# An audio tower on one Trainium2 core: casts of the experts' weights one tile sooner, and two low parts made elsewhere

## The chip, the core and the metric

The kernel runs on 1 core of one Trainium2 chip. The metric is the device time of one execution in microseconds, taken as the median of several runs. The core has five engines that run their own instruction queues in order and meet through semaphores: TensorE (PE, matmuls), VectorE (DVE), ScalarE (ACT), GpSimd (POOL) and SyncE (SP, which only issues DMAs here).

## What is computed

The reference, cut to what matters: a causal convolution over 32 taps with two projections, a state-space convolution over the layer norm, and a mixture of experts over the layer norm. The change lies in the last of the three.

```python
x: (128, 125, 256)
def ffn(x, rW1, rb1, rW2, rb2, rW3, rb3, eW1, eb1, eW2, eb2):      # x: (B=128, T=126, C=256)
    h = relu(x @ rW1 + rb1)                                        # router, HID = 1024
    h = relu(h @ rW2 + rb2)
    scales = softmax(h @ rW3 + rb3)                                # E = 8 experts
    topk_scales, topk_experts = top_k(scales, 2)
    # a token's place among its batch's tokens of that expert; only the first 19 are kept
    keep = pos < int(T / E * 1.25)
    dispatched[e, b, pos] = x[b, t]
    hh = relu(einsum('ebnc,ech->ebnh', dispatched, eW1) + eb1)     # layer 1 of an expert
    eout = einsum('ebnh,ehc->ebnc', hh, eW2) + eb2                 # layer 2
    return sum_k topk_scales * eout[topk_experts, b, pos]
h = tok(x); h = h + attn(layernorm(h)); h = h + ffn(layernorm(h), ...)
```

## The kernel before

**Stages.** The tokens, the state-space convolution and the router take the first 2194 us; the experts take the rest. The matmuls of router and experts work on float32 numbers that are split in two: a high part (the number cast to the PE's float32 form, "hi") and a low part (the rest, "lo"), and each product is three matmuls (lines 93 to 95: hi x hi, lo x hi, hi x lo). So every operand has a cast, made by ACT or DVE, and a subtraction, made by DVE or POOL. The activations that feed the router's logits are split into three bfloat16 parts instead (`a2_part[0..2]`): DVE makes the first part and the rest (`a2_rest`, lines 1270 and 1273), POOL the second and third from the rest (`low_parts`, lines 1074 and 1076).

**The router's last group.** The router goes through 32 groups of 4 batches; each layer has NT = 8 tiles. In the last group (`prep=False`) POOL also issues the gathers of the experts' first two tiles between its low parts (`first_gathers`). Then every engine runs `after()`: PE computes the logits when all 8 tiles have their low parts (`a2_low_ready`), ACT casts the first expert's w1, w2 and the first x and then copies the logits, DVE makes the low parts of w1 and w2 (lines 1410 and 1413), turns x's second tile, chooses the experts, and so on. A barrier ends the block, and `phase_experts` begins.

**The experts.** The 8 experts run one after the other; expert e = 2i + q, where i is the turn of the loop (turn 0 and the last stand alone, the two between are a hardware loop) and q = 0, 1. An expert has 19 slots for each of 128 batches, in TPE = 5 tiles of SPT = 4 slots (the last of 3), so a tile is 512 columns (384 the last). PE does layer 1 of tile j and then layer 2 of the tile before. Layer 1 goes in HC = 8 tiles of the hidden size (t), through 4 PSUM buffers; ACT makes a relu of each (line 1831, 4 relu buffers), and DVE its cast and low part (lines 1860 and 1862). PE may write a PSUM buffer again once its relu is made, and ACT a relu buffer once the low part of its last content is made.

What feeds a tile, in program order on each engine:
- POOL, for tile j: `split_x` of tile j (line 1761), the gathers of tile j + 2 (indirect DMAs, line 760), at j = 1 `split_w1` (line 1728) and at j = 2 `split_w2` (line 1732) of the next expert, and the scatter of tile j - 2 (indirect DMAs that add to the result, line 1752).
- ACT, for tile j: 8 relus, with the scaling of tile j - 2's output behind relu 1 (line 1820) and x's cast for tile j + 1 behind relu 3 (line 1798); then `w1_high` (line 1802) behind tile 1 and `w2_high` (line 1806) behind tile 2, each for the next expert.
- DVE: the splits, one transpose of a gathered tile (line 769) in their middle, and behind them the bias adds of tile j - 1's output (lines 1884 and 1886), which read PSUM. Behind tile 2 it also makes the tables of the next expert (lines 1871 to 1873).
- SP: the move of a turned tile through memory, and at j = 0 the loads of the next expert's tables, w1 and w2 (`load_w`, lines 1682 and 1684, after `w_ready` has counted the low parts of the expert before).

The semaphore `w_ready` counts the low parts of w1 and w2; layer 1 of expert 0 wants 1, layer 2 and SP's loads for expert 1 want 2. `first_x` counts the steps of the first two tiles of x, and `part_made` those of the last group's x2.

Of the kernel before, what the change touches and what calls it, by code (L numbers as in the profile page):

```python
# [5 lines left out]
F32 = mybir.dt.float32  # L6
# [799 lines left out]
def phase_router(nc, A, scratch, w, raw, raw2_in, xn, y_stored, h1_first, h1_first_in, raw3, small_in, filled, result, d):  # L806
# [8 lines left out]
    with ExitStack() as ctx:  # L815
# [226 lines left out]
        @block.gpsimd  # L1042
        def _(pool):
            early_gone(pool)
            pool.wait_ge(left_first, 16)
            pool.wait_ge(h2_ready, 1)
            pool.memset(w["earlier"][:], 1.0).then_inc(made, 1)
            pool.memset(w["balance"][:], -1.0).then_inc(made, 1)
            pool.wait_ge(made, 1)

            pool.affine_select(out=w["earlier"][:], in_=w["earlier"][:], compare_op=ALU.is_gt, fill=0.0, base=0,
                               pattern=[[1, T]], channel_multiplier=-1).then_inc(consts_ready, 1)

            pool.wait_ge(made, 2)

            pool.affine_select(out=w["balance"][:], in_=w["balance"][:], compare_op=ALU.is_gt, fill=1.0, base=0,
                               pattern=[[1, T]], channel_multiplier=-1).then_inc(consts_ready, 1)
            pool.iota(w["token"][:], pattern=[[0, 8]], base=0, channel_multiplier=1,
                      allow_small_or_imprecise_dtypes=True).then_inc(consts_ready, 1)
            pool.iota(w["first_row"][:], pattern=[[0, 8]], base=0, channel_multiplier=T,  # L1060
                      allow_small_or_imprecise_dtypes=True).then_inc(consts_ready, 1)
            pool.iota(w["rank"][:], pattern=[[0, GB], [-1, E]], base=E, channel_multiplier=0,
                      allow_small_or_imprecise_dtypes=True).then_inc(consts_ready, 1)
            pool.iota(w["slot_no"][:], pattern=[[0, GB * E], [1, CAP]], base=0, channel_multiplier=0,
                      allow_small_or_imprecise_dtypes=True).then_inc(consts_ready, 1)

            def low_parts(g, between=None):

                wait_apart(pool, logT_done, g, passed_pool)
                for t in range(NT):  # L1070
                    m = g * NT + t + 1
                    rest = a2_rest[:, t % 2]
                    wait_apart(pool, lo_ready, g * TILES + NT + t + 1, passed_pool)
                    pool.tensor_copy(a2_part[1][:, t], rest).then_inc(a2_mid_ready, 1)  # L1074
                    wait(pool, a2_mid_ready, m)
                    pool.tensor_tensor(a2_part[2][:, t], rest, a2_part[1][:, t], ALU.subtract).then_inc(a2_low_ready, 1)  # L1076
                    if between is not None:
                        between(t)

            def first_gathers(t):  # L1080
                if 3 <= t <= 6:
                    if t == 3:
                        pool.wait_ge(x2_stored, 16 * NG)
                        pool.wait_ge(d["first_row_at"], 2)
                    n = (t - 3) // 2
                    two = range(0, 2) if t % 2 else range(2, 4)
                    gather_slots(pool, scratch, d, n, 0, n * SPT, two)

            low_parts(0)
            with pool.Fori(1, NG - 1) as g:  # L1090
                low_parts(g)
            low_parts(NG - 1, first_gathers)
            pool.wait_ge(d["first_x"], CC)
            for c in range(CC):
                ins = pool.tensor_tensor(columns(d["x_lo"][0], c, SPT), columns_read(d, 0, c, SPT),
                                         columns(d["x_hi"][0], c, SPT).bitcast(F32), ALU.subtract)
            ins.then_inc(d["first_x"], 1)
# [120 lines left out]
        def _(dve):  # L1218
# [119 lines left out]
            def turn(g, route=True, prep=True):  # L1338
# [23 lines left out]
                if not prep:  # L1362
                    rest_of_x2()
                    splits(g, 1, [0, 1])
                    slots(g - 1)
                    meta_of(g - 1)
                    splits(g, 1, [2])
                    part2()
                    dve.memset(d["row_at"][0][P - SQ:P], 0).then_inc(d["first_row_at"], 1)
                    splits(g, 1, [3])  # L1370

                    dve.wait_ge(d["first_meta"], 16)
                    dve.wait_ge(d["first_row_at"], 1)
                    dve.tensor_scalar(d["row_at"][0][0:FIRST_BATCHES], d["meta_in"][0][0:FIRST_BATCHES, 0],
                                      w["first_row"][0:FIRST_BATCHES, 0:1], None, ALU.add).then_inc(d["first_row_at"], 1)
                    splits(g, 1, [4, 5, 6])
                    dve.wait_ge(d["gathered0"], 16 * SPT)
                    turn_tile(dve, d, 0, SPT).then_inc(d["x_turned"], 1)
                    splits(g, 1, [7])
                    return  # L1380
                splits(g, 1, [0])
                stats_of(g + 1)
# [24 lines left out]
            def after():  # L1407
                for c in range(CC):
                    dve.wait_ge(d["first_hi"], c + 1)
                    ins = dve.tensor_tensor(d["w1_lo"][0][:, c], d["w1_raw"][:, c], d["w1_hi"][0][:, c].bitcast(F32), ALU.subtract)  # L1410
                ins.then_inc(d["w_ready"], 1)
                dve.wait_ge(d["first_hi"], CC + 1)
                dve.tensor_tensor(d["w2"][0][:, :, 1], d["w2_raw"][:], d["w2"][0][:, :, 0].bitcast(F32), ALU.subtract)\
                   .then_inc(d["w_ready"], 1)
                dve.wait_ge(d["gathered1"], 16 * SPT)
                dve.wait_ge(d["x_moved0"], 16)
                turn_tile(dve, d, 1, SPT).then_inc(d["x_turned"], 1)
# [156 lines left out]
def phase_experts(nc, A, scratch, w, d, result):  # L1574
# [14 lines left out]
    with ExitStack() as ctx:  # L1589
# [135 lines left out]
        def _(pool):  # L1725
# [44 lines left out]
            def turn(i, first=False, last=False):  # L1770
                for q in range(2):
                    for j in range(TPE):
                        if first and q == 0 and j == 1:
                            pool.wait_ge(d["first_x"], CC + 4)
                        if not (first and q == 0 and j == 0):
                            split_x(2 * i + q, j, q, first and q == 0 and j == 1)
                        if not (last and q == 1 and j >= TPE - 2):
                            gather(*two_after(i, q, j))
                        if j == 1 and not (last and q == 1):
# [11 lines left out]
        def _(act):  # L1791


            def x_high(i, q, j):
                n, s = at_buffer(i, q, j)
                wait_apart(act, x_moved[s], X_MOVED * (n + 1), passed_act)
                for c in range(CC):
                    act.copy(columns(x_hi[s], c, slots_of(j)), columns_read(d, s, c, slots_of(j))).then_inc(x_hi_done, 1)
# [23 lines left out]
            def turn(i, first=False, last=False):  # L1822
                for q in range(2):
                    for j in range(TPE):
                        e, n = 2 * i + q, slots_of(j) * B
                        for t in range(HC):
# [7 lines left out]
                                scale(*two_before(i, q, j))  # L1834
                            if t == 3 and not (first and q == 0 and j == 0) and not (last and q == 1 and j == TPE - 1):
                                x_high(*one_after(i, q, j))
                        if j == 1 and not (last and q == 1):
                            w1_high(2 * i + q + 1, 1 - q)
                        if j == 2 and not (last and q == 1):
                            w2_high(2 * i + q + 1, 1 - q)  # L1840

            in_turns(act, turn)
# [4 lines left out]
        def _(dve):  # L1847
# [40 lines left out]
            def turn(i, first=False, last=False):  # L1888
                for q in range(2):
                    for j in range(TPE):  # L1890
# [11 lines left out]
                        if not at_start:  # L1902
                            add_bias(*one_before(i, q, j))

            in_turns(dve, turn)
            add_bias(E // 2 - 1, 1, TPE - 1)

# [133 lines left out]
```

## Time and profile before

| what | value |
|---|---|
| median of 3 runs | 3166.28 us (3166.03 to 3174.55) |
| the profiled execution | 3164.04 us, of which the span from first to last instruction is 3162.3 us |
| PE busy | 2976.1 us, 94% of the span |
| DVE, POOL, ACT busy | 1916.9, 1229.3, 997.7 us |
| mean granted clock of PE | 0.972 of full speed |
| expert stage, from its first matmul | 2194.87 to 3162.3 us |

The rows below come from the page and the trace of this one execution. A time at a row's start is in us from the span's start. What stands in brackets at a row's end is the idle time of that engine just before, and what ended it. Matmuls overlap in the pipe, so the starts of two of them tell their pace (0.23 us at full speed for 512 columns), and not the duration of one.

### The profile page before, as it was taken

How to read it: one execution, taken by the hardware profiler on the slowest of the kernel's cores; microseconds unless marked ns; L12 is line 12 of the kernel's file. 1: busy time of each engine (PE TensorE's matmuls, PEld its weight loads, DVE VectorE, ACT ScalarE, POOL GpSimd, SP SyncE). 2: the span in 40 equal slices, each digit the busy share in tenths (PEclk: the TensorE clock that was granted, in tenths of full speed). 3: DMA queues.
4: the chain of work that ended last, by engine and by line, in shares of the span. 5: the costliest groups of instructions: out<-in, count | busy, mean ns of one | idle time of the engine just before them, and what ended most of it. 6: DMA issues, size and time to landing. Idle time of an engine off the chain costs nothing. (4 is left out here: it accounts for less than half of the span.)

```text
span 3162.3 us, 46859 instructions
## 1 busy us (share of the span) xinstructions
PE 2976.1 (94%) x15155; PEld 2480.5 (78%) x15155; DVE 1916.9 (61%) x4331; ACT 997.7 (32%) x1709; POOL 1229.3 (39%) x1102
## 2 busy tenths in 40 slices
PE   8868899999999999999999999997999898899898
PEld 7867688888888888888888888885788787787787
DVE  6767665565655655656556556565566565566575
ACT  3664322222222222222222222232342342333332
POOL 3941222222233232222322322224557556556554
PEclk9989899999999999999999999998999999999999
DMA  4658411111111111111111111103345344354343
GB/s 134 175 151 255 171 57 52 54 60 61 40 61 60 51 57 54 60 61 41 61 60 47 56 59 60 58 30 105 92 114 125 79 113 111 75 122 114 78 104 45
DMA packets 277192, 265.91 MB, mean 84 GB/s; under 512 B 26616, under 2 KB 257234, under 8 KB 275074
## 3 DMA queue, kind: packets, MB, share of 16 engines
q1 hardware_dynamic: 243692, 209.86, 21.2%
q0 software_dynamic: 31632, 54.61, 9.1%
q8 instruction: 50, 0.82, 0.1%
q14 instruction: 52, 0.43, 0.0%
q10 hardware_dynamic: 1766, 0.20, 0.0%
HBM read 138.64 MB, written 125.96 MB: 84 GB/s over the span
## 5 line engine op out<-in xcount | busy, mean ns | idle before, releaser
L93 PE MATMUL ps_m<-a_hi,w_hi 128*128 128x512 f32 x2048 | 806.8, 394 | 0.0
L95 PE MATMUL ps_m<-a_hi,w_lo 128*128 128x512 f32 x2048 | 797.8, 390 | 0.0
L94 PE MATMUL ps_m<-a_lo,w_hi 128*128 128x512 f32 x2048 | 797.0, 389 | 0.0
L1128 ACT ACTIVATE relu<-ps_m,rb 128x512 f32<-128x512 f32 x512 | 352.2, 688 | 1281.3 <-PE ps_m L95 1280.6
L1074 POOL CAST a_part<-a_rest 128x512 bf16<-128x512 f32 x256 | 193.3, 755 | 1298.8 <-DVE a_rest L1273 1298.8
L1270 DVE CAST a_part<-relu 128x512 bf16<-128x512 f32 x256 | 109.3, 427 | 587.3 <-ACT relu L1128 586.5
L95 PEld LDWEIGHTS ps_m<-a_hi,w_lo 128*128 128x128 f32 x2048 | 384.5, 188 | 81.4
L93 PEld LDWEIGHTS ps_m<-a_hi,w_hi 128*128 128x128 f32 x2048 | 384.7, 188 | 79.4 <-DVE w_lo L960 0.5
L94 PEld LDWEIGHTS ps_m<-a_lo,w_hi 128*128 128x128 f32 x2048 | 384.8, 188 | 77.2
L1942 PE MATMUL ps_o<-d_w,d_a_hi 128*128 128x512 f32 x1216 | 423.5, 392 | 0.0
L1831 ACT ACTIVATE d_relu<-ps_d,d_b 128x512 f32<-128x512 f32 (+1 forms) x320 | 208.9, 664 | 614.7 <-PE ps_d L95 606.3
L1944 PE MATMUL ps_o<-d_w,d_a_lo 128*128 128x256 f32 x1216 | 339.9, 279 | 0.0
L1076 POOL TENSOR_TENSOR a_part<-a_rest,a_part 128x512 bf16<-128x512 f32 x256 | 325.4, 1271 | 20.5
L93 PE MATMUL ps_d<-d_x_hi,d_w_hi 128*128 128x512 f32 (+1 forms) x640 | 259.0, 405 | 78.1 <-POOL d_x_lo L1761 69.7
L1860 DVE CAST d_a_hi<-d_relu 128x512 fp32r<-128x512 f32 (+1 forms) x320 | 198.5, 620 | 202.3 <-ACT d_relu L1831 201.4
L1942 PEld LDWEIGHTS ps_o<-d_w,d_a_hi 128*128 128x128 f32 x1216 | 228.2, 188 | 48.9
L94 PE MATMUL ps_d<-d_x_lo,d_w_hi 128*128 128x512 f32 (+1 forms) x640 | 255.3, 399 | 4.1 <-issue 4.1
L95 PE MATMUL ps_d<-d_x_hi,d_w_lo 128*128 128x512 f32 (+1 forms) x640 | 254.0, 397 | 0.0
L1944 PEld LDWEIGHTS ps_o<-d_w,d_a_lo 128*128 128x128 f32 x1216 | 230.7, 190 | 1.3
L1862 DVE TENSOR_TENSOR d_a_lo<-d_relu,d_a_hi 128x512 fp32r<-128x512 f32 (+1 forms) x320 | 223.6, 699 | 11.0
L93 PEld LDWEIGHTS ps_d<-d_x_hi,d_w_hi 128*128 128x128 f32 x640 | 127.9, 200 | 106.6 <-issue 48.5
L1265 DVE TENSOR_TENSOR a_lo<-relu,a_hi 128x512 fp32r<-128x512 f32 x256 | 202.9, 793 | 8.8
(279 smaller groups left out, 4435.3 us busy)
## 6 DMA issues: line engine op xcount, KB each, us to landing
turned_rows_scratch<-d_turned SPq DMA_DIRECT2D x40, 512.0 KB, 2.7
d_gath<-turned_rows_scratch SPq DMA_DIRECT2D x160, 128.0 KB, 3.0
w_raw<-in_L_ffn_eW SPq DMA_DIRECT2D x16, 1024.0 KB, 7.1
h_scratch<-xn SPq DMA_DIRECT2D x64, 252.0 KB
result<-c_h SPq DMA_DIRECT2D x32, 504.0 KB
x_scratch<-c_x SPq DMA_DIRECT2D x32, 504.0 KB
turned_scratch<-c_h SPq DMA_DIRECT2D x31, 512.0 KB, 2.6
xT_raw<-turned_scratch SPq DMA_DIRECT2D x124, 128.0 KB, 2.8
```

The costliest lines, as they stand in the source:

```text
L93: pe.matmul(out, w_hi, x_hi, start=start, stop=False)
L94: pe.matmul(out, w_hi, x_lo, start=False, stop=False)
L95: return pe.matmul(out, w_lo, x_hi, start=False, stop=stop)
L1074: pool.tensor_copy(a2_part[1][:, t], rest).then_inc(a2_mid_ready, 1)
L1076: pool.tensor_tensor(a2_part[2][:, t], rest, a2_part[1][:, t], ALU.subtract).then_inc(a2_low_ready, 1)
L1128: act.activation(relu[:, t % RELU], ps_m[t % MM][:, 0:GW], ACT.Relu, bias=bias[:, t:t + 1]).then_inc(relu_done, 1)
L1265: dve.tensor_tensor(a1_lo[:, t], relu[:, t % RELU], a1_hi[:, t].bitcast(F32), ALU.subtract)\
L1831: act.activation(relu[:, t % RELU, 0:n], ps_m[t % MM][:, 0:n], ACT.Relu, bias=b1[:, bass.ds(e * HC + t, 1)]).then_inc(relu_done, 1)
L1860: dve.tensor_copy(a_hi[s][:, t, 0:n], relu[:, t % RELU, 0:n]).then_inc(hi_ready, 1)
L1862: dve.tensor_tensor(a_lo[s][:, t, 0:n], relu[:, t % RELU, 0:n], a_hi[s][:, t, 0:n].bitcast(F32), ALU.subtract).then_inc(lo_ready, 1)
L1942: pe.matmul(ps_o[r][:, 0:2 * C], a_hi[s][:, k, rows_at], w2[q][:, k].rearrange("p h c -> p (h c)"), start=(k == 0), stop=(k == HC - 1))
L1944: last = pe.matmul(ps_o[r][:, 0:C], a_lo[s][:, k, rows_at], w2_hi[q][:, k], start=False, stop=(k == HC - 1), skip_group_check=True)
```

## The change

It has five edits.

1. In the last group POOL's `low_parts` does tiles 0 to 6 only. DVE makes the second and third part of tile 7 itself, behind its own rest, and counts the first step on `part_made`.
2. DVE's subtraction for w2's low part of expert 0 leaves `after()` of the router and stands at the start of DVE's queue in `phase_experts`.
3. POOL's split of x for tile 1 of expert 0 comes at tile 0, ahead of the gathers of tile 2.
4. `w1_high` moves from behind tile 1 to behind tile 0.
5. `w2_high` moves from behind tile 2 to behind tile 1.

```diff
-            def low_parts(g, between=None):
+            def low_parts(g, tiles=range(NT), between=None):
                 wait_apart(pool, logT_done, g, passed_pool)
-                for t in range(NT):
+                for t in tiles:
...
-            low_parts(NG - 1, first_gathers)
+            low_parts(NG - 1, range(NT - 1), first_gathers)
...
-                    splits(g, 1, [7])
+                    splits(g, 1, [NT - 1])
+                    rest = a2_rest[:, (NT - 1) % 2]
+                    dve.wait_ge(lo_ready, NG * TILES)
+                    dve.tensor_copy(a2_part[1][:, NT - 1], rest).then_inc(part_made, 1)
+                    dve.wait_ge(part_made, 5)
+                    dve.tensor_tensor(a2_part[2][:, NT - 1], rest, a2_part[1][:, NT - 1], ALU.subtract).then_inc(a2_low_ready, 1)
                     return
...
-                dve.wait_ge(d["first_hi"], CC + 1)
-                dve.tensor_tensor(d["w2"][0][:, :, 1], d["w2_raw"][:], d["w2"][0][:, :, 0].bitcast(F32), ALU.subtract)\
-                   .then_inc(d["w_ready"], 1)
...
-                        if first and q == 0 and j == 1:
+                        if first and q == 0 and j == 0:
                             pool.wait_ge(d["first_x"], CC + 4)
-                        if not (first and q == 0 and j == 0):
-                            split_x(2 * i + q, j, q, first and q == 0 and j == 1)
+                            split_x(0, 1, 0, first=True)
+                        elif not (first and q == 0 and j == 1):
+                            split_x(2 * i + q, j, q)
...
+                        if j == 0 and not (last and q == 1):
+                            w1_high(2 * i + q + 1, 1 - q)
                         if j == 1 and not (last and q == 1):
-                            w1_high(2 * i + q + 1, 1 - q)
-                        if j == 2 and not (last and q == 1):
                             w2_high(2 * i + q + 1, 1 - q)
...
+            dve.wait_ge(d["first_hi"], CC + 1)
+            dve.tensor_tensor(w2_lo[0], w2_raw[:], w2_hi[0].bitcast(F32), ALU.subtract).then_inc(w_ready, 1)
             in_turns(dve, turn)
```

On ACT, in the second expert (its tiles 0, 1 and 2 of four slots; `d_w_hi` is w1's cast, `d_w` w2's, `d_out` the scaling, `d_x_hi` x's cast). Before:

```order
289 L1831 ACTIVATE d_relu<-ps_d,d_b 128x512 x6
290 L1820 ACTIVATE d_out<-d_out,d_gate 128x256 x3
291 L1831 ACTIVATE d_relu<-ps_d,d_b 128x512 x2
292 L1798 CAST d_x_hi<-d_gath 128x4x4x32 x2
293 L1831 ACTIVATE d_relu<-ps_d,d_b 128x512 x4
294 L1802 CAST d_w_hi<-w_raw 128x2048
295 L1831 ACTIVATE d_relu<-ps_d,d_b 128x512 x2
296 L1820 ACTIVATE d_out_b<-d_out_b,d_gate 128x256 x4
297 L1831 ACTIVATE d_relu<-ps_d,d_b 128x512 x2
298 L1798 CAST d_x_hi<-d_gath 128x4x4x32 x2
299 L1831 ACTIVATE d_relu<-ps_d,d_b 128x512 x4
300 L1806 CAST d_w<-w_raw 128x8x256
```

And in the changed kernel, at the same place of ACT's queue:

```order
289 L1834 ACTIVATE d_relu<-ps_d,d_b 128x512 x4
290 L1805 CAST d_w_hi<-w_raw 128x2048
291 L1834 ACTIVATE d_relu<-ps_d,d_b 128x512 x2
292 L1823 ACTIVATE d_out<-d_out,d_gate 128x256 x3
293 L1834 ACTIVATE d_relu<-ps_d,d_b 128x512 x2
294 L1801 CAST d_x_hi<-d_gath 128x4x4x32 x2
295 L1834 ACTIVATE d_relu<-ps_d,d_b 128x512 x4
296 L1809 CAST d_w<-w_raw 128x8x256
```

Each cast has moved up by one tile: w1's now stands ahead of the relus of tile 1, w2's ahead of those of tile 2.

On POOL, from the router's end through tile 2 of expert 0. Before:

```order
246 L1095 TENSOR_TENSOR d_x_lo<-d_gath,d_x_hi 128x4x4x32 x2
247 L815 UNCONDITIONAL_BRANCH
248 L1724 UNCONDITIONAL_BRANCH
249 L760 DMA d_gath<-x_scratch,d_row_at 128x256 x4
250 L1761 TENSOR_TENSOR d_x_lo<-d_gath,d_x_hi 128x4x4x32 x2
251 L1766 TENSOR_TENSOR d_x_lo<-d_last_rows,d_x_hi 128x8x4
252 L760 DMA d_gath<-x_scratch,d_row_at 128x256 x4
253 L1728 TENSOR_TENSOR d_w_lo<-w_raw,d_w_hi 128x2048
254 L1761 TENSOR_TENSOR d_x_lo<-d_gath,d_x_hi 128x4x4x32 x2
```

And in the changed kernel:

```order
244 L1095 TENSOR_TENSOR d_x_lo<-d_gath,d_x_hi 128x4x4x32 x2
245 L815 UNCONDITIONAL_BRANCH
246 L1726 UNCONDITIONAL_BRANCH
247 L1763 TENSOR_TENSOR d_x_lo<-d_gath,d_x_hi 128x4x4x32 x2
248 L1768 TENSOR_TENSOR d_x_lo<-d_last_rows,d_x_hi 128x8x4
249 L760 DMA d_gath<-x_scratch,d_row_at 128x256 x8
250 L1730 TENSOR_TENSOR d_w_lo<-w_raw,d_w_hi 128x2048
251 L1763 TENSOR_TENSOR d_x_lo<-d_gath,d_x_hi 128x4x4x32 x2
```

The split of x for tile 1 (two operations and the last rows) has passed the four gathers of tile 2. POOL's order in the later experts is the same as before.

On DVE, at the end of the router's last group (`a_part` and `a_rest` are `a2_part` and `a2_rest`), with - for before and + for the changed kernel:

```order
 L1270 CAST a_part<-relu 128x512
 L1273 TENSOR_TENSOR a_rest<-relu,a_part 128x512
-L1410 TENSOR_TENSOR d_w_lo<-w_raw,d_w_hi 128x1024 x2
-L1413 TENSOR_TENSOR d_w<-w_raw,d_w 128x8x256
+L1382 CAST a_part<-a_rest 128x512
+L1384 TENSOR_TENSOR a_part<-a_rest,a_part 128x512
+L1415 TENSOR_TENSOR d_w_lo<-w_raw,d_w_hi 128x1024 x2
 L769 STREAM_TRANSPOSE d_turned<-d_gath 128x1024
```

DVE has two operations more ahead of w1's low part, and w2's low part is gone from here.

## Rows read from the trace of the kernel before

**Rows 1.** The page, part 1: busy time, share of the span, instructions.

```profile
PE 2976.1 (94%) x15155; PEld 2480.5 (78%) x15155; DVE 1916.9 (61%) x4331; ACT 997.7 (32%) x1709; POOL 1229.3 (39%) x1102
```

**Rows 2.** Waits from 2194 us on: total us, times, longest us.

```profile
POOL d_w_lo L1728 <- ACT d_w_hi L1802: 85.6, 7, 12.6
POOL d_w L1732 <- ACT d_w L1806: 75.5, 7, 11.7
PE ps_d L93 <- POOL d_x_lo L1761: 69.7, 13, 6.3
```

**Rows 3.** Timeline, PE: first matmul of expert 3's tiles 1, 2, 3.

```profile
2568.48 0.40 PE L93 MATMUL ps_d<-d_x_hi,d_w_hi 128*128 128x512 f32 x1
...
2595.38 0.79 PE L93 MATMUL ps_d<-d_x_hi,d_w_hi 128*128 128x512 f32 x1 [4.43 <-POOL d_x_lo L1761]
...
2625.42 0.79 PE L93 MATMUL ps_d<-d_x_hi,d_w_hi 128*128 128x512 f32 x1 [6.32 <-POOL d_x_lo L1761]
```

**Rows 4.** Stretches, tile 1 to 4: length; PE, PEld, DVE, ACT, POOL busy; clock, DMA.

```profile
2568.48:2649.27 80.79, 70.03 (x338) 58.74 (x337) 45.39 (x78) 26.49 (x43) 46.85 (x32) 0.94 0.35 80
...
sum 486.15, PE 422.63 PEld 354.28 DVE 273.27 ACT 158.99 POOL 279.29; mean PE 70.44 PEld 59.05 DVE 45.55 ACT 26.50 POOL 46.55
...
3056.48:3123.40 66.92, 66.92 (x338) 56.64 (x337) 47.01 (x74) 23.03 (x41) 30.16 (x22) 1.00 0.32 64
```

**Rows 5.** Timeline, POOL, expert 3: splits and the first scatter of two tiles.

```profile
2582.56 4.67 POOL L1728 TENSOR_TENSOR d_w_lo<-w_raw,d_w_hi 128x2048 fp32r<-128x2048 f32 x1 [12.42 <-ACT d_w_hi L1802]
...
2592.21 3.04 POOL L1761 TENSOR_TENSOR d_x_lo<-d_gath,d_x_hi 128x512 fp32r<-128x512 f32 x2
...
2610.72 4.67 POOL L1732 TENSOR_TENSOR d_w<-w_raw,d_w 128x2048 fp32r<-128x2048 f32 x1 [10.17 <-ACT d_w L1806]
...
2653.62 1.61 POOL L1752 DMA_INDIRECT result<-d_out_b,d_row_at  x1 [6.06 <-ACT d_out_b L1820]
```

**Rows 6.** Timeline, ACT, expert 3, tile 1: first relu and the cast behind.

```profile
2570.25 0.69 ACT L1831 ACTIVATE d_relu<-ps_d,d_b 128x512 f32<-128x512 f32 x1 [9.01 <-PE ps_d L95]
...
2580.58 1.90 ACT L1802 CAST d_w_hi<-w_raw 128x2048 fp32r<-128x2048 f32 x1
```

**Rows 7.** Timeline, SP: the load of w2 for expert 4.

```profile
2546.29 0.40 SPq L1684 DMA_DIRECT2D w_raw<-in_L_ffn_eW  x1
```

**Rows 8.** The page, part 6: DMA issues, KB each, median us to landing.

```profile
w_raw<-in_L_ffn_eW SPq DMA_DIRECT2D x16, 1024.0 KB, 7.1
...
d_gath<-x_scratch,d_row_at POOLq DMA_INDIRECT x152, 2.8
...
raw_w<-in_L_ffn_rW SPq DMA_DIRECT2D x1, 1024.0 KB, 18.6
```

**Rows 9.** Timeline, DVE, expert 3: the table beside POOL's split of w2.

```profile
2611.89 3.53 DVE L1871 TENSOR_SCALAR d_row_at<-d_meta,first_row 128x19 int32<-128x19 f32 x1 [1.70 <-POOLq L1748]
```

**Rows 10.** Timeline, PE: the logits; layer 1 of expert 0's tiles 1 and 4.

```profile
2180.97 0.62 PE L1465 MATMUL ps_x<-a_part,w 128*32 128x512 bf16 x4 [5.45 <-POOL a_part L1076]
...
2213.80 0.80 PE L93 MATMUL ps_d<-d_x_hi,d_w_hi 128*128 128x512 f32 x1 [5.82 <-POOL d_x_lo L1766]
...
2290.88 0.33 PE L93 MATMUL ps_d<-d_x_hi,d_w_hi 128*128 128x384 f32 x1
```

**Rows 11.** Timeline, ACT, the router's end: x's cast, the logits' copy.

```profile
2180.58 1.14 ACT L1202 CAST d_x_hi<-d_gath 128x512 fp32r<-128x512 f32 x2 [0.87 <-DMA d_gath<-turned_rows_scratch]
2183.78 0.58 ACT L1133 COPY logT<-ps_x 128x512 f32<-128x512 f32 x1 [2.06 <-PE ps_x L1465]
```

**Rows 12.** Timeline, DVE, the router's end: transpose, rest, low part of w2.

```profile
2171.70 1.24 DVE L769 STREAM_TRANSPOSE d_turned<-d_gath 128x1024 f32<-128x1024 f32 x1
...
2176.53 0.69 DVE L1273 TENSOR_TENSOR a_rest<-relu,a_part 128x512 f32<-128x512 f32 x1
...
2179.83 3.23 DVE L1413 TENSOR_TENSOR d_w<-w_raw,d_w 128x2048 fp32r<-128x2048 f32 x1
```

**Rows 13.** Timeline, POOL, start of the experts: first gather of tile 2.

```profile
2205.78 1.18 POOL L760 DMA_INDIRECT d_gath<-x_scratch,d_row_at  x1 [20.37 <-DVE d_gate L1873]
```

## The prediction

> **What bounds the kernel now.** I read the page first: PE is busy for 94% of the span [rows 1], so time can only come from the places where PE is idle or slow. The list of waits of the expert stage (from 2194 us on) names them: PE waited 13 times, 69.7 us in all, for POOL's low part of x (line 1761), and POOL in turn waited 85.6 and 75.5 us, 7 times each, for ACT's casts of the next expert's w1 and w2 [rows 2]. The timeline of PE in expert 3 shows the pattern: the first matmul of layer 1 of tile 1 comes without idle time, that of tile 2 after 4.43 us of it, that of tile 3 after 6.32 [rows 3]. The stretch from tile 1 to tile 4 takes 80.79 us there. In expert 7, which prepares no further expert and so has no such wait, the same three tiles take 66.92 us, 22.3 a tile, at a granted clock of 1.00 against 0.94 [rows 4]. That is the yardstick of what an uninterrupted PE does, and it holds the second price of a gap: PE was busy 70.03 us instead of 66.92, because the granted clock falls to its lower level (1.2 GHz instead of 2.4) after the idle pieces and layer 1 then starts on slow matmuls (0.79 us for the first, 0.40 where there was no gap [rows 3]).
>
> POOL's timeline tells why x is late [rows 5]. Before the split of w1 (2582.56, 4.67 us) POOL stood 12.42 us, so it had been free since 2570.14; it waited for ACT's cast, which comes only after the eighth relu of tile 1, at 2580.58 [rows 6]. Three scatters and x's split queue behind; x is ready at 2595.25 and PE starts at 2595.38. The same happens a tile later with w2, whose split begins at 2610.72 and has four scatters behind it.
>
> **Part 1: the casts one tile sooner.** They need the weights and ACT. The second load is issued at 2546.29 [rows 7]; one of this size lands 7.1 us later in the median [rows 8], at about 2553.4; the slowest row of that size is 18.6 us [rows 8], which would be 2564.9. ACT was idle for the 9.01 us before 2570.25 [rows 6], that is from 2561.2, when the relus of tile 0 are done. The cast of w1 (1.90 us) would run to 2563.1, in idle time even with the slowest landing (2566.8). The cast of w2 takes the old place of w1's, until 2582.48.
>
> POOL, tile 1: free at 2570.14, it now splits w1 at once, to 2575.0. The three scatters need ACT's scaling, which stands behind the second relu of tile 1 (the first is at 2570.25) and so comes before 2575; they run 1.6 us each with 0.3 between them [rows 5], to 2580.7, and x's split (3.04 us) to 2583.8 instead of 2595.25. PE's layer 2 ends at 2590.95 (2595.38 less 4.43), 7.2 us later. The gap of 4.43 goes, and what is late next is PE itself. POOL, tile 2: three gathers of 1.3 us to about 2588, the split of w2 to 2592.7. The scatters of tile 0 wait for ACT's scaling: in tile 4, whose layer 1 starts at 2649.27 (the end of the stretch in [rows 4]), they begin at 2653.62 [rows 5], 4.4 us behind it. So they begin at 2590.95 + 4.4 = 2595.3, and with 4 x 1.9 + 3.0 x is split at 2605.9; it is needed at 2590.95 + 22.3 = 2613.3. The second gap goes as well, with 7 us to spare. The sum: six experts (1 to 6) take 486.15 us from tile 1 to tile 4, by the yardstick 6 x 66.92 = 401.52 [rows 4], so **84.6 us**. Expert 7 is untouched.
>
> The price is on DVE. A 19-element operation of DVE that starts beside POOL's split of w2 takes 3.53 us and ends at 2615.42 [rows 9], when POOL's ends, at 2615.39 [rows 5]. So here DVE waits out POOL's operation. The split of w1 used to lie beside layer 2, where DVE adds biases out of PSUM; now it lies at 2570.3 to 2575.0, on DVE's first relu splits (from 2570.9), which are then up to 4.1 us late. Does PE notice? In expert 7 DVE is busy 47.01 of 66.92 us, 15.7 a tile with its waits beside x's split [rows 4]; with 4.1 more it has 19.8 of 22.3. ACT needs the low part of relu t - 4 before it makes relu t, so the last relu moves by about 1 us, and PE needs it only after layer 2, 11 us later. I take nothing for it; the bounds are 0 and, if the whole operation reached PE with a slow start behind it, 4.7 + 1.5 us an expert.
>
> The Trainium skill (SBUF — State Buffer, "Who interferes with whom") speaks against this placement: a GpSimd operation and a DVE operation with two SBUF inputs, or a DVE cast in its two-port mode, exclude each other, and the later one "fully blocks". The 3.53 us agree. By the rule DVE loses 4.1 us in each tile 1; by the count above the sum stays as it is.
>
> **Part 2: start of the expert stage.** Expert 0's tile 1 waits 5.82 us for x's split [rows 10], which is queued on POOL behind four gathers, and these behind DVE's table, 20.4 us of idleness [rows 13]. The split now stands ahead of them. All that it needs is there when the stage begins, so it ends near 2198; layer 1 of tile 0 ends at 2207.98 (2213.80 less 5.82). The 5.82 go. From 2213.80 to tile 4 at 2290.88 [rows 10] are 77.08 us, by the yardstick 66.92, 10.2 less: **16.0 us**. Behind it, with the 2.0 us of part 3: the gathers for tile 2 begin at 2203.8 (2205.78 before [rows 13]), end at 2209 and land 2.8 us later [rows 8]; DVE's transpose takes 1.24, and from its end to ACT's cast lie 7.6 us (2172.94 to 2180.58 for the first tile [rows 11, 12]). So x of tile 2 is cast at about 2221, split by 2224 and needed at 2228: 4 us, the thinnest margin. SP's load for expert 1 waits for the low part of w2. DVE makes that first thing in the stage (3.23 us [rows 12], to about 2195.5), while SP still issues its tables. I take 0; up to 3 us later, and PE's cover is ACT's idle stretch after the tile.
>
> **Part 3: the last group's tail.** PE's logits start at 2180.97, released by POOL's operation on the eighth tile [rows 10]. DVE has the rest at 2177.22 [rows 12] and now goes on itself with a cast and a subtraction of at most 0.69 us each, ready at 2178.6 or sooner, 2.4 us less. But the copy of the logits by ACT (2183.78, after 2.06 us of idleness) stands behind its cast of x, which ends at 2181.72 and hangs on a DMA that doesn't move [rows 11]. So 2.06 us at most arrive: **2.0 us**, with the bounds 0 (if x's cast came later) and 2.4. The 3.23 us of w2's low part leave DVE's queue ahead of a transpose and the routing; the routing waits for PE, so this is worth 0. At its new place DVE has 3 us until the first relu, which hide it; without them 3.23 would be on DVE alone, as in the paragraph before.
>
> **Sum.** 84.6 + 16.0 + 2.0 = 102.6 us. The profiled execution took 3164.04 us (span 3162.3), so 3061.4; the median of the runs shown is 2.2 above that execution, so **3063 us**.
>
> **The rivals.** A, the forecast: all gaps of this kind go.
> B, DVE becomes the bound in tile 1: for it speaks 19.8 of 22.3 us, against it that PE asks for the late splits 11 us later. At 2 to 6.2 us in each of 7 experts it costs 14 to 43: 3077 to 3106.
> C, only one gap goes, because tile 3's x hangs on the scatters and not on w2's split. For it: that gap is the larger one, and POOL also waits for ACT's scaling. Against it: in tile 4 POOL does the same and PE, in the stretch of expert 7, never waits. It gives back 6.3 + 1.5 us seven times, 55: 3118.
> D, the change doesn't do what it says: x is held by something that ends just when the casts do. Then parts 2 and 3 remain without the 10.2, 7.8 us: 3158.
> E, slower: the weights land late. ACT now stands at the cast of w1, so a late landing holds the relus, the four PSUM buffers fill and PE stops. From 2561.2 there are 9.0 us of idle ACT, and four of eight PSUM tiles are 5.6 us of layer 1, so it decides from a landing at 2576, 30 us after the issue. To end slower than before it must cost over 102.6 / 7 = 14.7 us an expert, a landing 44 us after the issue; at 16 us each it is 3173. The slowest such row is 18.6 us.
>
> **How the numbers follow.** A 0.83 (3056 to 3073), B 0.08, C 0.04, D 0.02, E 0.02, others 0.01. A measurement of this kernel can tell about 0.3% from no change, 9.5 us. A, B and C are faster by more; D is the same; E is slower: faster 0.96, same 0.02, slower 0.02. The range runs from 3056 (3061.4 less 5, since the sum counts no gain in the stretches from tile 4 to the next tile 1) to 3082, which takes in the cheap end of B.
>
> **What would show it.** Right: PE's waits for x nearly vanish; tile 1 to tile 4 takes 67 us in every expert at a granted clock of 1.00; the split of w1 begins within 2 us of layer 1 of tile 1 and one of DVE's first casts there takes over 3 us; layer 1 of expert 0's tile 1 follows tile 0 at once. Wrong: PE waits for a relu in tile 1 or 2 (B), a gap before tile 3 only (C), gaps as before (D), or idle time of ACT before the cast of w1 that a DMA ends (E).

## The result and the profile after

| | before | after |
|---|---|---|
| median | 3168.72 us (3166.03 to 3174.55, 4 runs) | 3064.73 us (3061.28 to 3067.87, 4 runs) |
| ratio | | 0.9669, 95% interval 0.9649 to 0.969 |
| span of the profiled execution | 3162.3 us | 3065.8 us |
| mean granted clock of PE in it | 0.972 | 0.982 |

The changed kernel is 104 us (3.3%) faster. The forecast was 3063 us, with a gain of 102.6 us.

The list of PE's waits from 2190 us on has no POOL in it any more, where 69.7 us stood before [rows 2], and 5.8 us more ahead of expert 0's tile 1 [rows 10]. It is complete here (us in total, times, longest us). What is left in the experts are two stops of 4.1 and 2.5 us without a releaser, at the start of expert 4, where the loop jumps back; the kernel before has them too, with 4.1 and 1.8 us:

```profile
PE ps_r L1482 <- DVE chosen_bf L1310: 4.6, 1, 4.6
PE ps_d L94 <- issue: 4.1, 1, 4.1
PE ps_d L93 <- issue: 2.5, 1, 2.5
PE ps_x L1503 <- DVE onehot L1324: 1.5, 1, 1.5
PE ps_d L93 <- PEq L815: 0.8, 1, 0.8
PE ps_x L1493 <- issue: 0.3, 1, 0.3
```

The stretches from tile 1 to tile 4 answer to [rows 4] (columns as there): length, busy time of PE, PEld, DVE, ACT and POOL, PE's clock, DMA. The first is expert 3, the second the sum of experts 1 to 6:

```profile
2528.96:2595.88 66.92, 66.92 (x339) 56.69 (x337) 51.90 (x78) 24.72 (x42) 47.34 (x32) 1.00 0.43 96
...
sum 401.52, PE 401.52 PEld 340.24 DVE 310.88 ACT 148.51 POOL 285.11; mean PE 66.92 PEld 56.71 DVE 51.81 ACT 24.75 POOL 47.52
```

Each of the six is 66.92 us at full clock, to the last digit the stretch of expert 7 before. DVE's busy time in expert 3 rose from 45.39 to 51.90 us for the same 78 instructions: these 6.5 us are no work, but waiting beside POOL, as in the DVE rows below. POOL in expert 3 (answers to [rows 5]):

```profile
2529.62 1.01 POOL L760 DMA_INDIRECT d_gath<-x_scratch,d_row_at  x1 [0.30 <-issue]
2530.66 4.66 POOL L1730 TENSOR_TENSOR d_w_lo<-w_raw,d_w_hi 128x2048 fp32r<-128x2048 f32 x1
2535.48 1.62 POOL L1754 DMA_INDIRECT result<-d_out,d_row_at  x1 [0.17 <-issue]
...
2540.56 3.11 POOL L1763 TENSOR_TENSOR d_x_lo<-d_gath,d_x_hi 128x512 fp32r<-128x512 f32 x2
```

The 12.42 us of standing still ahead of the split of w1 are gone; it begins 1.7 us after layer 1 of the tile (2528.96). ACT made the cast in its idle time behind tile 0, and DVE pays (ACT first, then DVE, same tile):

```profile
2521.61 1.89 ACT L1805 CAST d_w_hi<-w_raw 128x2048 fp32r<-128x2048 f32 x1
2530.73 0.69 ACT L1834 ACTIVATE d_relu<-ps_d,d_b 128x512 f32<-128x512 f32 x1 [7.22 <-PE ps_d L95]
```

```profile
2531.45 4.16 DVE L1863 CAST d_a_hi<-d_relu 128x512 fp32r<-128x512 f32 x1 [1.26 <-ACT d_relu L1834]
2535.64 0.69 DVE L1865 TENSOR_TENSOR d_a_lo<-d_relu,d_a_hi 128x512 fp32r<-128x512 f32 x1
```

A cast of 0.42 us takes 4.16 and ends at 2535.61, when POOL's split has ended (2535.32).

At the router's end, ACT's queue (answers to [rows 11]): the logits' copy now has no idle time ahead of it, it stands directly behind x's cast.

```profile
2181.91 0.69 ACT L1128 ACTIVATE relu<-ps_m,rb 128x512 f32<-128x512 f32 x1 [4.75 <-PE ps_m L95]
...
2187.24 1.14 ACT L1202 CAST d_x_hi<-d_gath 128x512 fp32r<-128x512 f32 x2 [0.96 <-DMA d_gath<-turned_rows_scratch]
2188.28 0.58 ACT L1133 COPY logT<-ps_x 128x512 f32<-128x512 f32 x1
```

**Where the difference lies.** The start of the experts' first matmul, before and after, is 2194.87 and 2199.39 us, so the changed kernel is later at that point. The last relu of the router already begins 6.6 us later (2181.91 here; 2175.35 before), with code that the change doesn't touch. By the starts of PE's matmuls the two traces part in the first stage, before 200 us. This is the spread of executions: over the 14 traces of this study the router's last relu begins between 2175.4 and 2183.8 us, whatever the kernel. So everything below is compared by stretches first, from the start of one matmul to the start of another, and only then by times:

| stretch | before | after | less |
|---|---|---|---|
| router's last matmul to the experts' first | 19.6 | 17.6 | 2.0 |
| expert 0, tile 0 to tile 4 | 96.01 | 79.51 | 16.5 |
| experts 1 to 6, tile 1 to tile 4 | 486.15 | 401.52 | 84.6 |
| tile 4 to the next tile 1, behind expert 3 (the loop jumps back) | 47.05 | 47.20 | -0.15 |
| the same behind the other experts, each | 38.73 | 38.74 | 0.0 |
| tile 4 of expert 7 to the end | 38.9 | 38.8 | 0.1 |

Together 103.1 us; the spans differ by 96.5, which is this less the 6.6 us of the first stage.

### The profile page after: what moved, and what is told of

It reads as the page before. It is cut to its first block and busy times, and to the rows that moved or that the text cites. A ratio compares the mean times of both kernels' runs of the same rounds, so it can differ in the third digit from the quotient of the medians.

```text
span 3065.8 us, 46863 instructions
## 1 busy us (share of the span) xinstructions
PE 2954.7 (96%) x15155; PEld 2470.0 (81%) x15155; DVE 1963.1 (64%) x4333; ACT 997.0 (33%) x1709; POOL 1234.3 (40%) x1100
## 5 line engine op out<-in xcount | busy, mean ns | idle before, releaser
L1863 DVE CAST d_a_hi<-d_relu 128x512 fp32r<-128x512 f32 (+1 forms) x320 | 255.4, 798 | 91.4 <-ACT d_relu L1834 90.7
L93 PE MATMUL ps_d<-d_x_hi,d_w_hi 128*128 128x512 f32 (+1 forms) x640 | 247.7, 387 | 3.3 <-issue 2.5
L94 PE MATMUL ps_d<-d_x_lo,d_w_hi 128*128 128x512 f32 (+1 forms) x640 | 246.8, 386 | 4.1 <-issue 4.1
L1865 DVE TENSOR_TENSOR d_a_lo<-d_relu,d_a_hi 128x512 fp32r<-128x512 f32 (+1 forms) x320 | 242.4, 758 | 11.0
L95 PE MATMUL ps_d<-d_x_hi,d_w_lo 128*128 128x512 f32 (+1 forms) x640 | 247.0, 386 | 0.0
L93 PE MATMUL ps_m<-xT_hi,w_hi 128*128 128x512 f32 x512 | 204.9, 400 | 2.6 <-DVE xT_lo L1252 2.6
```

Of the source, the lines that this page charges most:

```text
L93: pe.matmul(out, w_hi, x_hi, start=start, stop=False)
L94: pe.matmul(out, w_hi, x_lo, start=False, stop=False)
L95: return pe.matmul(out, w_lo, x_hi, start=False, stop=stop)
L1863: dve.tensor_copy(a_hi[s][:, t, 0:n], relu[:, t % RELU, 0:n]).then_inc(hi_ready, 1)
L1865: dve.tensor_tensor(a_lo[s][:, t, 0:n], relu[:, t % RELU, 0:n], a_hi[s][:, t, 0:n].bitcast(F32), ALU.subtract).then_inc(lo_ready, 1)
```

## The experiments

The theory: a cast that comes late holds POOL, and POOL holds x's split and PE; with the casts in time PE never waits, and what DVE loses beside POOL is covered. The rivals: DVE as the bound (B), only one of two gaps caused by the casts (C), another cause (D). The kernel before ran beside each experiment, and the ratios are against it.

**The casts alone.** The kernel before with the last hunk but one of the diff:

```diff
-                        if j == 1 and not (last and q == 1):
+                        if j == 0 and not (last and q == 1):
                             w1_high(2 * i + q + 1, 1 - q)
-                        if j == 2 and not (last and q == 1):
+                        if j == 1 and not (last and q == 1):
                             w2_high(2 * i + q + 1, 1 - q)
```

> The kernel before with edits 4 and 5 alone: the casts of w1 and w2 one tile sooner. Theory (late casts hold POOL, POOL holds x, x holds PE): the gaps of experts 1 to 6 go (84.6 us) and that of expert 0 before tile 3 (6.1 + 1.5 us), 92 us less than before, about 3074 us; every stretch from tile 1 to tile 4 takes 67 us at a granted clock of 1.00. The 5.82 us at the start of the expert stage stay. Rival (the start and tail edits carry part of the gain, or DVE is held by POOL's split of w1 and holds PE): less than 85 us, stretches of 69 us or more.

Measured: 3077.4 us (3075.22 to 3080.49), ratio 0.9713 (0.9697 to 0.9729), 91.5 us less. Of PE's waits for POOL only the one of expert 0's tile 1 is left:

```profile
PE ps_d L93 <- POOL d_x_lo L1766: 5.8, 1, 5.8
```

Every stretch from tile 1 to tile 4 took 66.7 to 66.9 us in experts 1 to 7. So the casts carry seven eighths of the change, as the theory says.

**The casts put back** in the changed kernel (the same hunk the other way round, edits 1 to 3 stay).

> The changed kernel with the casts back in their old places (edits 1 to 3 alone). Theory: 2.0 us of the tail and 8.3 us at the start of the expert stage remain as a gain, about 3156 us; the stretches from tile 1 to tile 4 take 81 us as before. Rival (the parts need each other): under 3 us or over 20 us of gain.

Measured: 3167.17 us (3160.73 to 3171.73, 10 runs), ratio 0.9993 (0.9982 to 1.0003). The expectation was wrong: of its 10.3 us next to nothing is left. The tail is 17.5 us, as expected, but expert 0 from tile 0 to tile 4 takes 94.74 us instead of about 87.7:

```profile
2194.99:2289.73 94.74, 84.37 (x385) 70.30 (x385) 65.10 (x97) 31.94 (x51) 52.21 (x38) 0.91 0.40 108
```

PE's waits for POOL are 14 here, 73.9 us. Before, they were 13 with 69.7 us and the one of 5.8 us ahead of expert 0's tile 1, 14 as well: that one is gone, and another has come. The next experiment shows where it is. The stretches of experts 1 to 6 add up to 489.8 us here and to 486.6 and 488.9 in the traces of the next run and of the tail's, against 486.15 before, so this sum moves by 3.7 us with the same order of work.

**x's early split alone.** The kernel before with edit 3:

```diff
-                        if first and q == 0 and j == 1:
+                        if first and q == 0 and j == 0:
                             pool.wait_ge(d["first_x"], CC + 4)
-                        if not (first and q == 0 and j == 0):
-                            split_x(2 * i + q, j, q, first and q == 0 and j == 1)
+                            split_x(0, 1, 0, first=True)
+                        elif not (first and q == 0 and j == 1):
+                            split_x(2 * i + q, j, q)
```

> The kernel before with edit 3 alone: POOL splits x of tile 1 of expert 0 ahead of the gathers of tile 2. Theory: layer 1 of tile 1 follows that of tile 0 at once, 5.8 us of waiting and 2.5 us of slow start go, the gap before tile 3 (6.1 us) stays: 8.3 us less, about 3158 us. Rival (the gathers for tile 2, now some 3 us later, hold tile 2): the wait turns up before tile 2 and the gain is under 5 us.

Measured: 3170.7 us (3166.07 to 3172.26, 10 runs), ratio 1.0003 (0.9993 to 1.0012): no change. The wait before tile 1 is gone, and a new one stands before tile 2, as the rival said. PE at the start of expert 0's tile 2, then POOL and ACT ahead of it:

```profile
2240.57 0.79 PE L93 MATMUL ps_d<-d_x_hi,d_w_hi 128*128 128x512 f32 x1 [4.98 <-POOL d_x_lo L1761]
```

```profile
2220.69 1.09 POOL L760 DMA_INDIRECT d_gath<-x_scratch,d_row_at  x1 [0.30 <-issue]
2233.00 4.62 POOL L1728 TENSOR_TENSOR d_w_lo<-w_raw,d_w_hi 128x2048 fp32r<-128x2048 f32 x1 [11.22 <-ACT d_w_hi L1803]
2237.55 2.97 POOL L1761 TENSOR_TENSOR d_x_lo<-d_gath,d_x_hi 128x512 fp32r<-128x512 f32 x2
```

```profile
2227.66 1.14 ACT L1799 CAST d_x_hi<-d_gath 128x512 fp32r<-128x512 f32 x2 [7.93 <-DMA d_gath<-turned_rows_scratch]
2230.99 1.92 ACT L1803 CAST d_w_hi<-w_raw 128x2048 fp32r<-128x2048 f32 x1
```

POOL had issued the gathers by 2221.8 and then stood 11.22 us for the cast of w1. This cast was late for two reasons. It stood behind tile 1, as before; and ACT, ahead of it, stood 7.93 us for the gathered and turned x of tile 2, with four relus of tile 1 and the cast of w1 queued behind. That x came little later than in the kernel before (its last DMAs were issued 22.6 us behind the experts' first matmul, 21.7 before), but tile 1 came 5.7 us sooner, so ACT got to it too early. The cast of w1 began 17.7 us behind layer 1 of tile 1 (2213.34), where it begins 12.1 us behind in expert 3 before [rows 3, 6].

The late x alone makes no wait of PE: the changed kernel has the same stop of ACT, 7.38 us in its trace, but with w1's cast already made. The late cast alone would have made none either, by an estimate from those 12.1 us: x's split would have ended about 2235.0, and PE was ready for tile 2 at 2235.59. No run tests this, and 0.6 us is a thin margin.

In the kernel before, POOL stood for this cast too, but tile 1 began so late that x's split still ended (2237.44) ahead of PE's tile 2 (2238.61):

```profile
2230.28 4.67 POOL L1728 TENSOR_TENSOR d_w_lo<-w_raw,d_w_hi 128x2048 fp32r<-128x2048 f32 x1 [10.72 <-ACT d_w_hi L1802]
```

So the parts are not additive: expert 0 from tile 0 to tile 4 takes 96.0 us before, 88.0 with the casts alone, 95.9 with the early split alone, 79.5 with both.

**One cast at a time.** The kernel before with w1's cast at j == 0 and w2's left at j == 2:

> The kernel before with w1's cast one tile sooner, w2's cast where it was. Theory (each late cast makes its own gap, for the tile behind it): the 4.4 us before tile 2 and its slow start go, the 6.3 us before tile 3 stay; a stretch from tile 1 to 4 takes 66.9 + 7.9 = 74.8 us, 35 us less than before in all, about 3131 us. Rival (tile 3's gap is caught up from the delay of tile 2): both gaps go, 3075 us. Rival (w1's cast is not what holds tile 2): nothing changes, 3166 us.

Measured: 3134.35 us (3132.09 to 3137.04), ratio 0.989 (0.9873 to 0.9906), 34.6 us less. And with w2's cast at j == 1, directly behind w1's:

> The kernel before with w2's cast directly behind w1's, both behind tile 1. Theory: the gap before tile 2 stays (4.4 us and 1.3 of slow start), the one before tile 3 goes (6.3 and 1.5 us, in seven experts), 55 us less than before, about 3111 us; a stretch of 72.7 us. Rival C of the prediction (tile 3's x hangs on the scatters and ACT's scaling, not on w2's split): the 6.3 us stay, 3166 us.

Measured: 3114.98 us (3112.07 to 3118.38), ratio 0.9829 (0.9813 to 0.9845), 53.9 us less. The first matmul behind the gap that stays in expert 3, then the stretch, for w1 alone:

```profile
2614.15 0.79 PE L93 MATMUL ps_d<-d_x_hi,d_w_hi 128*128 128x512 f32 x1 [6.33 <-POOL d_x_lo L1761]
```

```profile
2563.05:2639.18 76.13, 69.80 (x338) 58.61 (x337) 51.76 (x78) 24.84 (x42) 47.57 (x32) 0.93 0.37 84
```

And the same two for w2 alone:

```profile
2576.29 0.79 PE L93 MATMUL ps_d<-d_x_hi,d_w_hi 128*128 128x512 f32 x1 [4.44 <-POOL d_x_lo L1761]
```

```profile
2549.38:2623.18 73.80, 69.36 (x338) 58.34 (x337) 48.90 (x78) 26.53 (x43) 47.33 (x32) 0.95 0.39 87
```

The 6.3 us belong to w2's cast and the 4.4 to w1's, each for itself. Rival C is out: without the late w2 the scatters and ACT's scaling leave no gap. The stretches of experts 1 to 6 were 0.7 and 0.9 us longer than expected (75.5 and 73.6 on average against 74.8 and 72.7). The extra is in PE's busy time at the lower clock: in expert 3 the granted clock over the 10 us behind the gap was 0.69 and 0.74 here, and 0.82 and 0.85 behind the same gaps before. What made the lower clock last longer stays open.

**The tail alone.** The kernel before with edits 1 and 2.

> The kernel before with edits 1 and 2 alone: DVE makes the last lower parts itself, and the low part of w2 comes at the start of the expert stage. Theory: from the end of the router's last matmuls to the first matmul of the experts 17.6 us instead of 19.6, 2.0 us less than before, which the times can't tell from no change. Rival (ACT's cast of x or DVE's work holds the routing): 19 us or more.

Measured: 3166.38 us (3162.5 to 3172.39, 10 runs), ratio 0.9993 (0.9984 to 1.0003), no change by the times. The stretch in the profile is 17.7 us against 19.6, so about 2 us are there and lie below what the times can tell. One trace of this stretch is no firm measure: over the five traces of kernels with the old tail it takes 18.8 to 19.7 us, over the seven with just edits 1 and 2 in it 17.0 to 17.7, on average 19.5 and 17.5.

**w2's low part put back** into the router's tail of the changed kernel (edit 2 undone).

> The changed kernel with edit 2 undone: DVE makes w2's low part in the router's tail again, behind its two new operations. The prediction took edit 2 for worth nothing. By it the stretch from the router's last matmul to the experts' first stays at 17.6 us. Rival (with the logits 2 us sooner, DVE's 3.2 us of w2 and the transpose behind it now end after the logits are there, at about 15 us less 3.2): 18.5 to 19 us, so edit 2 would carry about 1 us of the 2.

Measured: 3063.49 us (2 runs), the stretch 18.0 us. DVE's queue there:

```profile
2182.21 2.28 DVE L1418 TENSOR_TENSOR d_w<-w_raw,d_w 128x2048 fp32r<-128x2048 f32 x1
2184.41 1.24 DVE L769 STREAM_TRANSPOSE d_turned<-d_gath 128x1024 f32<-128x1024 f32 x1
2185.95 0.19 DVE L1299 TENSOR_TENSOR logit<-ps_r,rb 126x32 f32<-126x32 f32 x1 [0.30 <-PE ps_r L1478]
```

The subtraction took 2.28 us instead of 3.23, since POOL has no part of the eighth tile to make beside it (before, that work ended 1.1 us into the subtraction), and the transpose ended 0.3 us ahead of the logits. Edit 2 carries 0.4 us at most, less than the stretch differs between traces of the same tail; "nothing" was nearly right, and the rival's 1 us too much.

**POOL's split of w1 behind the scatters.** The changed kernel with

```diff
-                        if j == 1 and not (last and q == 1):
-                            split_w1(2 * i + q + 1, 1 - q)
...
                         if not (first and q == 0 and j < 2):
                             scatter(*two_before(i, q, j))
+                        if j == 1 and not (last and q == 1):
+                            split_w1(2 * i + q + 1, 1 - q)
```

> The changed kernel with POOL's split of w1 behind the three scatters of tile 1 instead of ahead of them. Theory (POOL's subtraction shuts out DVE's splits for its length, and PE has room for that): DVE's first cast of tile 1, 4.16 us in the changed kernel, takes 0.43 again, another DVE operation about 8 us later takes over 4, x of tile 2 is ready at about the same time, and the kernel's time stays within 0.3%. Rival (the long cast has another cause, such as ACT): it stays where it is. Rival (the lock costs PE something in the changed kernel): faster by 10 us or more.

Measured: 3064.16 us (3062.16 to 3067.21), the same as the changed kernel. DVE in expert 3, tile 1, the first cast and one 7.5 us later; then POOL:

```profile
2526.11 0.43 DVE L1863 CAST d_a_hi<-d_relu 128x512 fp32r<-128x512 f32 x1 [1.26 <-ACT d_relu L1834]
...
2533.61 8.22 DVE L1863 CAST d_a_hi<-d_relu 128x512 fp32r<-128x512 f32 x1
```

```profile
2533.86 5.17 POOL L1730 TENSOR_TENSOR d_w_lo<-w_raw,d_w_hi 128x2048 fp32r<-128x2048 f32 x1
2538.49 3.03 POOL L1763 TENSOR_TENSOR d_x_lo<-d_gath,d_x_hi 128x512 fp32r<-128x512 f32 x2
```

The long cast moves with POOL's split, so the split is its cause. It is longer than expected: one cast waited for three POOL operations in a row (2533.86 to 2541.52) and ended at 2541.83. The same tile of experts 1 to 6 has one cast of 8.2 to 8.8 us each time. PE didn't notice these 7.8 us either.

**The split of w1 done twice and three times.** The changed kernel with the operation repeated on POOL (the same numbers are written again), each repetition waited for. Here once more, with the semaphore's counts in the waits of the other engines moved to match; in the other kernel the loop runs twice, with 4 * (e - 1) for 3 * (e - 1):

```diff
+                for again in range(1):
+                    pool.tensor_tensor(w1_lo[q][:], w1_raw[:], w1_hi[q][:].bitcast(F32), ALU.subtract).then_inc(w_ready, 1)
+                    wait_apart(pool, w_ready, 2 + 3 * (e - 1) + again + 1, passed_pool)
                 pool.tensor_tensor(w1_lo[q][:], w1_raw[:], w1_hi[q][:].bitcast(F32), ALU.subtract).then_inc(w_ready, 1)
```

> The changed kernel with POOL's split of w1 done twice in experts 1 to 7 (the same numbers written again), which adds 4.7 us of POOL and of shut-out DVE to tile 1 of each expert before. Theory (x of tile 2 has 7 us to spare and DVE's late splits are needed only a layer later): x comes 2.4 us before PE needs it, PE doesn't wait, the time stays within 3 us of the changed kernel's. Rival B (DVE is next to the bound in tile 1, 15.7 + 8.9 of 22.3 us): PE waits for relus or low parts, 2 to 5 us in each of 7 experts, 14 to 35 us more.

> The changed kernel with POOL's split of w1 done three times, 9.4 us more in tile 1. Theory: x of tile 2 is now 2 to 2.5 us late and PE starts slow behind that gap: 3.5 to 4 us in each of 7 experts, 15 to 35 us more, with POOL's split of x named as what ended the wait. Rival B: PE waits for DVE or ACT, 50 us more or beyond.

Twice: 3071.66 us (3064.46 to 3073.68), ratio 0.9689 (0.9673 to 0.9705). By the times that is 7 us above the changed kernel's 3064.73, more than the 3 us expected, with overlapping spreads; the kernel before ran 2 us slower beside it too, so the times alone leave a small cost open. The profiled execution, the fastest of the four, has no wait of PE for POOL, ACT or DVE in the experts, and its stretches are 66.92 us each. ACT's relus do wait for DVE there, 42 times and 45.2 us in all against 6 times and 4.0 us in the changed kernel: DVE's loss reaches ACT and stops there. Three times: 3085.25 us (3084.69 to 3088.72), ratio 0.9729 (0.9713 to 0.9746), 20.5 us more than the changed kernel. Expert 3's stretch, twice and three times, and PE's waits for POOL in the last:

```profile
2524.41:2591.33 66.92, 66.92 (x338) 56.71 (x337) 58.25 (x78) 25.02 (x42) 52.41 (x33) 1.00 0.43 96
```

```profile
2539.38:2609.74 70.36, 68.35 (x339) 57.71 (x337) 64.11 (x78) 25.24 (x42) 57.86 (x34) 0.98 0.39 88
```

```profile
PE ps_d L93 <- POOL d_x_lo L1766: 15.1, 7, 3.6
```

With 9.4 us more on POOL, x of tile 2 is 1.6 to 3.6 us late in seven experts, and it is POOL's x that PE waits for. DVE is busy 64.11 of 70.36 us there, waiting included, and PE's waits for a relu are 0.4 us in all. So the room is as the prediction counted it: 7 us on POOL's side, and DVE isn't the bound even with three times the split to wait out. Rival B is out for the changed kernel.

**The loop written out.** The changed kernel with the experts' hardware loop of two turns replaced:

```diff
-            with eng.Fori(1, E // 2 - 1) as i:
+            for i in range(1, E // 2 - 1):
                 turn(i)
```

> The changed kernel with the experts' hardware loop of two turns written out. PE's one remaining stop in the expert stage, 2.5 and 4.1 us with nothing that the profile shows as its cause, comes where the loop jumps back. Theory (the jump back costs it): both go, with the slow start behind them, 8 us less, about 3057 us. Rival (it is the work of that place, or instructions arriving late in any case): it stays.

Measured: 3056.52 us (3053.03 to 3061.78), ratio 0.9636 (0.9619 to 0.9652). The stretch over the place where the loop jumped back (tile 3 of expert 3 to tile 1 of expert 4), in the changed kernel and with the loop written out:

```profile
2573.57:2643.08 69.51, 62.95 (x323) 54.47 (x321) 46.05 (x73) 24.03 (x43) 38.58 (x31) 0.95 0.52 124
```

```profile
2576.19:2637.24 61.05, 61.05 (x323) 53.40 (x321) 45.84 (x73) 24.07 (x43) 38.94 (x30) 1.00 0.59 141
```

8.5 us less: 6.6 of idle PE and 1.9 of slow clock behind it. The jump back costs them: where the loop is entered (behind expert 1) and left (behind expert 5) the changed kernel has no such stop, the stretch from tile 4 to the next tile 1 being 38.74 us there. The new kernel is the fastest but one of the study.

**The logits' copy first.** The same, and ACT copies the logits ahead of its cast of x in the router's tail.

> As the one with the loop written out, and ACT copies the logits before it casts the first x in the router's tail. Theory (that copy now waits for ACT's cast of x, 1.5 us): the stretch from the router's last matmul to the experts' first falls from 17.6 to about 16.1 us, in all about 3055 us. Rival (x's cast, now behind the copy, or POOL's split of x holds the routing): 17.6 us or more.

Measured: 3054.27 us (3051.4 to 3058.1), ratio 0.9632 (0.9616 to 0.9649), not to be told from the one above. The stretch of the tail is 17.8 us, no shorter. The copy does come 0.9 us sooner after the last relu (5.55 us behind it, 6.42 with the loop written out alone), and DVE gives it back:

```profile
2186.53 0.19 DVE L1300 TENSOR_REDUCE m<-logit 126x4 f32<-126x32 f32 x1
2186.76 1.24 DVE L1301 TENSOR_TENSOR logit<-logit,m 126x32 f32<-126x32 f32 x1
```

```profile
2185.46 2.48 POOL L1095 TENSOR_TENSOR d_x_lo<-d_gath,d_x_hi 128x512 fp32r<-128x512 f32 x2 [6.38 <-ACT d_x_hi L1203]
```

A subtraction of 32 numbers a partition, 0.19 us in the changed kernel, takes 1.24 and ends at 2188.00; POOL's split of x ends at 2187.94. The routing now falls on POOL's split, as the second half of the rival said.

## Why the prediction was right

**Part 1** (84.6 us) came out as 84.6. What was forecast is the 401.52 us of the changed kernel; the 486.15 are the ones that the prediction had read. Its steps hold in the trace: the cast in ACT's idle time behind tile 0 (2521.61 to 2523.50), POOL's split 1.7 us after layer 1 begins, x of tile 2 split by 2543.67 and needed at 2551.26, 7.6 us of margin where 7.2 were counted. For tile 3 the scatters began 5.2 us behind layer 1 and not 4.4, and x was there at 2566.57 of 2573.57: 7.0 us. The yardstick, expert 7's stretch, was exact. The choice to take nothing for DVE's late splits rested on the place where PE next asks for them, one layer later, and the repeated split confirmed it. Even the 1 us that it allowed for the last relu wasn't used: this relu begins 11.5 us behind layer 1 of expert 3's tile 1 before and after.

**Part 2** (16.0 us) came out as 16.5, with the thin margin as counted: x of expert 0's tile 2 was split by 2230.18 and needed at 2234.28, 4.1 us. The sum is right, but it is right only together with part 1. Where the prediction priced the edits without the casts, in rival D, it let 5.8 us of part 2 remain (3158 us), and the expectations of two experiments said 8.3. Both were wrong: the early split alone gives 0.1 us, and the changed kernel with the casts put back took 3167.17. The 5.82 us of waiting had been hiding another wait behind it, for the x of tile 2 and the cast of w1 behind that in ACT's queue. The prediction had followed this x on its way to ACT and found a margin of 4 us, but only for a kernel with the casts moved.

**Part 3** (2.0 us) came out as 2.0, bounded by ACT's cast of x as said; over the traces of the old and the new tail the averages differ by the same 2.0.

**The sum** of the stretches is 103.1 against 102.6. That the median (3064.73) lies within 2 us of the 3063 is in part luck: the first stage alone moves executions by up to 8 us.

**The rivals.** B and C were tested and fell; D fell with the result. E (weights that land late) didn't occur: ACT had no idle time before any cast of w1 that a DMA ended. It wasn't tried with slower loads.

## What to carry to other kernels

When an engine waits, follow the wait back through every queue to the first instruction that could have run earlier; here two 1.9 us casts, each put one slot too late in a third engine's queue, cost 14 us an expert. Ask of each wait that an edit removes whether it hides another one, also of another engine and for other data, and price the edits together, since they need not add up. Use a stretch of the same work that has no such wait as the yardstick: the difference to it holds the slow restarts too, which were a fifth of this gain.

## What the runs showed of the hardware that was not expected

One DVE cast can be shut out by several POOL operations in a row, not only by the first: 8.22 us beside 5.17 and 3.03 us of POOL with no gap between, and 8.2 to 8.8 us in six experts. Where POOL waited 0.18 us between two such operations (w1's split done twice, expert 3), DVE ended one operation there and began the next (4.14 us, then 5.08). The jump back of a hardware loop whose body holds some 1090 matmuls and 1200 weight loads cost PE 6.6 us of idleness and 1.9 us of slow clock; in straight code of the same work no such stop appears. Which part of the jump takes the time, no run here shows.
